# Sampling stage: ScalarE's window copies and row steps spread over the taps, and one row sum in four on GpSimd

### Which function is being tuned?

```python
def _mdcn(x, offset, mask, weight):        # DG, K, PAD = 4, 3, 1; K2 = 9
    ...
    py = hh[None, None, None, :, None] - PAD + ki[None, None, :, None, None] + dy
    px = ww[None, None, None, None, :] - PAD + kj[None, None, :, None, None] + dx
    ...
    v = gather(y0i, x0i) * ((1 - wy) * (1 - wx))[:, :, None] + gather(y0i, x0i + 1) * ((1 - wy) * wx)[:, :, None] + gather(y0i + 1, x0i) * (wy * (1 - wx))[:, :, None] + gather(y0i + 1, x0i + 1) * (wy * wx)[:, :, None]
    v = v * m[:, :, None]
    wr = weight.reshape(-1, DG, Cg, K2)
    return jnp.einsum('ogck,bgckhw->bohw', wr, v)
```

### What does the change do?

- The four window copies for the next pass are spread over taps 1, 3, 5 and 7, one each. The absolute value of the row distances moves from tap 4 to tap 2.
- The row sum of every fourth unit (the last quarter of each tap) is done by GpSimd, in three additions that depend on each other: two pairs of the five products, then the two pair sums, then the fifth product. VectorE writes that unit's product into buffers of its own (`prod_p`, two of them), and two buffers instead of three hold the other products.
- TensorE's transpositions wait for VectorE's sums and, in the second half, for GpSimd's as well. GpSimd's steps of the row weights are placed ahead of its sums of taps 1 and 6.

```diff
     QUARTERS = 4
     UNITS = QUARTERS * K2
+    DONE = (QUARTERS - 1) * K2
...
-        prod = [sb(f"prod{i}", [P, 4, SPAN]) for i in range(3)]
+        prod = [sb(f"prod{i}", [P, 4, SPAN]) for i in range(2)]
+        prod_p = [sb(f"prod_p{i}", [P, 4, SPAN]) for i in range(2)]
+        two, four = sb("two", [P, 2 * C, 2]), sb("four", [P, 2 * C])
...
-        BEFORE = {s_taps: 1, s_prod: 2, s_val: 3, s_v_ps: 1, s_valT: 1, s_fin: 1, s_fin_ps: 1}
-        FREE = {s_taps: 1, s_prod: 2, s_val: 3, s_v_ps: 3, s_valT: 3, s_out: 2, s_fin: 1, s_fin_ps: 1}
+        BEFORE = {s_taps: 1, s_prod: 2, s_val: 3, s_val_p: 2, s_v_ps: 1, s_valT: 1, s_fin: 1, s_fin_ps: 1}
+        FREE = {s_taps: 1, s_prod: 2, s_val: 3, s_val_p: 2, s_v_ps: 3, s_valT: 3, s_out: 2, s_fin: 1, s_fin_ps: 1}
...
+        def places(k, j, pt):
+            return val[pt][:, 2 * j:2 * j + 2, k % 2, :].rearrange("p b (r s) -> p r b s", r=2)
...
             def one(q, j, par):
-                pool.wait_ge(s_prod, UNITS * q + FREE[s_prod])
-                distances(pool, q + 1, 1 - par)
-                masked(pool, q + 1, 1 - par)
+                for k in range(K2):
+                    t = k // 2
+                    if k == 1:
+                        distances(pool, q + 1, 1 - par)
+                    if k == 6:
+                        masked(pool, q + 1, 1 - par)
+                    wait_apart(pool, s_prod, UNITS * q + QUARTERS * k + QUARTERS + FREE[s_prod], s_carrier)
+                    if k % 2 == 0:
+                        wait_apart(pool, s_v_ps, 2 * (TAPS2 * q + t - 1) + FREE[s_v_ps], s_carrier)
+                    of = prod_p[(K2 * par + k) % 2][:]
+                    each = of.rearrange("p a (s y) -> p (a s) y", y=WIN)
+                    pool.tensor_tensor(two[:], each[:, :, 0:2], each[:, :, 2:4], ALU.add).then_inc(s_two, 1)
+                    wait_apart(pool, s_two, K2 * q + k + 1, s_carrier)
+                    pool.tensor_tensor(four[:], two[:, :, 0], two[:, :, 1], ALU.add).then_inc(s_four, 1)
+                    wait_apart(pool, s_four, K2 * q + k + 1, s_carrier)
+                    pool.tensor_tensor(places(k, QUARTERS - 1, (TAPS2 * par + t) % 2),
+                                       four[:].rearrange("p (r b s) -> p r b s", r=2, b=2),
+                                       of.rearrange("p (r b) (s y) -> p r b s y", r=2, y=WIN)[:, :, :, :, WIN - 1],
+                                       ALU.add).then_inc(s_val_p, 1)
 
             passes(pool, one)
             pool.wait_ge(s_clear, done)
 
         @block.scalar
         def _(act):
-            def windows(q, j, par):
-
+            def window(q, j, par, g):
+
+                own = slice(g * W, g * W + W)
                 sh = act.value_load(shift_of[0:1, entry(q)], min_val=0, max_val=SHIFTS - 1)
-                act.wait_ge(s_rows[par], 16 * (j + 1))
-                wait_above(act, s_taps, UNITS * (q - 1) + FREE[s_taps])
-                for g in range(GRP):
-                    own = slice(g * W, g * W + W)
-                    src = rows[par][own, bass.ds(sh * WIN, XROWS), :].rearrange("p y c -> p c y")
-                    last = act.copy(win[par][own, g % 2, :, :], src)
-                last.then_inc(s_win, 1)
+                if g == 0:
+                    act.wait_ge(s_rows[par], 16 * (j + 1))
+                    wait_above(act, s_taps, UNITS * (q - 1) + FREE[s_taps])
+                last = act.copy(win[par][own, g % 2, :, :], rows[par][own, bass.ds(sh * WIN, XROWS), :].rearrange("p y c -> p c y"))
+                if g == GRP - 1:
+                    last.then_inc(s_win, 1)
 
...
-            def row_hats(q, par):
+            def row_distances(q, par):
                 flat = hat_y[par][:].rearrange("p n r -> p (n r)")
                 act.wait_ge(s_dist_y, q + 1)
                 act.activation(flat, flat, ACT.Abs).then_inc(s_abs_y, 1)
+
+            def row_hats(q, par):
+                flat = hat_y[par][:].rearrange("p n r -> p (n r)")
                 act.wait_ge(s_abs_y, q + 1)
                 act.activation(flat, flat, ACT.Relu, scale=-1.0, bias=ones[:, 0:1]).then_inc(s_raw_y, 1)
...
                     if k % 2 == 0 and k > 0:
                         for h in range(2):
                             copy_val(k // 2 - 1, TAPS2 * q + k // 2 - 1, h)
-                    if k == 5:
-                        windows(q + 1, j + par, 1 - par)
+                    if k % 2 == 1:
+                        window(q + 1, j + par, 1 - par, k // 2)
+                    if k == 2:
+                        row_distances(q + 1, 1 - par)
                     if k == 4:
                         row_hats(q + 1, 1 - par)
 
             act.wait_ge(s_zero, 1)
-            windows(0, 0, 0)
+            for g in range(GRP):
+                window(0, 0, 0, g)
+            row_distances(0, 0)
             row_hats(0, 0)
...
-            def weigh(u, U, par):
+            def weigh(u, q, par):
                 k, j = u // QUARTERS, u % QUARTERS
+                U, V = UNITS * q + u, DONE * q + (QUARTERS - 1) * k + j
                 dve.wait_ge(s_taps, U + 1 + FREE[s_taps])
-                dve.wait_ge(s_val, U - 2 + FREE[s_val])
+                if j < QUARTERS - 1:
+                    dve.wait_ge(s_val, V - 1 + FREE[s_val])
+                    to = prod[V_par(par, k, j)]
+                else:
+                    dve.wait_ge(s_val_p, K2 * q + k - 1 + FREE[s_val_p])
+                    to = prod_p[(K2 * par + k) % 2]
                 at = (k * NBLK + 2 * j) * GRP
                 hats = hat_y[par][:, at:at + 2 * GRP, :].rearrange("p (a g) y -> p a g y", g=2)
                 got = ps_t[u % 2][:].rearrange("p r (b s) -> p (r b) s", s=ROOM)[:, :, 0:SPAN]
-                dve.tensor_tensor(prod[u % 3][:].rearrange("p a (g c y) -> p a g c y", g=2, c=CG),
+                dve.tensor_tensor(to[:].rearrange("p a (g c y) -> p a g c y", g=2, c=CG),
                                   got.rearrange("p a (g c y) -> p a g c y", g=2, c=CG),
                                   hats.unsqueeze(3).to_broadcast([P, 4, 2, CG, WIN]), ALU.mult).then_inc(s_prod, 1)
...
-            def add_rows(u, U, T, pt):
+            def V_par(par, k, j):
+                return (DONE * par + (QUARTERS - 1) * k + j) % 2
+
+            def add_rows(u, q, par):
                 k, j = u // QUARTERS, u % QUARTERS
-                dve.wait_ge(s_prod, U + 1 + FREE[s_prod])
+                t = k // 2
+                if j == QUARTERS - 1:
+                    return
+                dve.wait_ge(s_prod, UNITS * q + u + 1 + FREE[s_prod])
                 if k % 2 == 0 and j == 0:
-                    dve.wait_ge(s_v_ps, 2 * (T - 1) + FREE[s_v_ps])
-                dve.tensor_reduce(val[pt][:, 2 * j:2 * j + 2, k % 2, :].rearrange("p b (r s) -> p r b s", r=2),
-                                  prod[u % 3][:].rearrange("p (r b) (s y) -> p r b s y", r=2, y=WIN), AX.X,
+                    dve.wait_ge(s_v_ps, 2 * (TAPS2 * q + t - 1) + FREE[s_v_ps])
+                dve.tensor_reduce(places(k, j, (TAPS2 * par + t) % 2),
+                                  prod[V_par(par, k, j)][:].rearrange("p (r b) (s y) -> p r b s y", r=2, y=WIN), AX.X,
                                   ALU.add).then_inc(s_val, 1)
...
 
             def turn(t, T, q, pt, h):
                 two = min(2, K2 - 2 * t)
-                pe.wait_ge(s_val, UNITS * q + QUARTERS * (2 * t + two - 1) + 2 * h + 2 + FREE[s_val])
+                k = 2 * t + two - 1
+                wait_apart(pe, s_val, DONE * q + (QUARTERS - 1) * k + 2 + h + FREE[s_val], s_carrier)
+                if h == 1:
+                    wait_apart(pe, s_val_p, K2 * q + k + 1 + FREE[s_val_p], s_carrier)
                 if t == 0 and h == 0:
...
```

More of the change, by code:

```diff
@@ L735, in sampling_phase @@
         s_prod = sem("prod")
-        s_val = sem("val")
+        s_val, s_val_p, s_two, s_four = sem("val"), sem("val_p"), sem("two"), sem("four")
         s_v_ps = sem("v_ps")
@@ L916, in begin @@
                 wait_apart(dve, s_hat_y, q + 1, s_carrier)
-                weigh(0, UNITS * q, par)
+                weigh(0, q, par)
             def one(q, j, par):
@@ L921, in one @@
                     if u + 1 < UNITS:
-                        weigh(u + 1, UNITS * q + u + 1, par)
+                        weigh(u + 1, q, par)
                     else:
                         begin(q + 1, 1 - par)
-                    t = u // QUARTERS // 2
-                    add_rows(u, UNITS * q + u, TAPS2 * q + t, (TAPS2 * par + t) % 2)
+                    add_rows(u, q, par)
                     if u == 5:
@@ L930, in one @@
                         add_image(q)
-                weigh(1, UNITS * (q + 1) + 1, 1 - par)
-                add_rows(0, UNITS * (q + 1), TAPS2 * (q + 1), TAPS2 * (1 - par) % 2)
+                weigh(1, q + 1, 1 - par)
+                add_rows(0, q + 1, 1 - par)
             def add_taps(q):
@@ L960, in _ @@
             begin(0, 0)
-            weigh(1, 1, 0)
-            add_rows(0, 0, 0, 0)
```

(6 more changed lines are left out.)

### What did one profiled run look like?

One profiled execution on the slowest core, in us unless ns is written; L12 is line 12 of the kernel. 1 busy time (PEld: TensorE's weight loads), 2 busy tenths in 40 slices (PEclk: granted clock), 3 DMA queues, 4 the chain that ended last, 5 costly groups with the idle time before them and its releaser, 6 DMA issues. The chain is left out here.

```text
span 4197.3 us, 85953 instructions
## 1 busy us (share of the span) xinstructions
PE 3074.1 (73%) x30776; PEld 1472.5 (35%) x30921; DVE 2565.3 (61%) x4225; ACT 1619.0 (39%) x2419; POOL 1421.4 (34%) x1212
## 2 busy tenths in 40 slices
PE   5994777777777589996321699999983988954485
PEld 3442444444444233343321122222221333343353
DVE  4775888887888656665433244444444888864364
ACT  1223565655656344442000244444431444410232
POOL 0001000100001056664777211111116776138674
PEclk9997899998999799996555899999995999965797
DMA  1113000000000000000110111111110000010113
GB/s 42 43 42 119 12 10 10 12 8 12 12 8 8 5 1 0 0 1 19 39 33 34 33 34 37 35 36 37 34 32 20 20 18 18 5 22 19 27 40 100
DMA packets 216451, 109.04 MB, mean 26 GB/s; under 512 B 188874, under 2 KB 192239, under 8 KB 216152
## 3 DMA queue, kind: packets, MB, share of 16 engines
q1 hardware_dynamic: 187624, 70.81, 6.9%
q0 software_dynamic: 28528, 34.01, 2.7%
HBM read 56.75 MB, written 51.02 MB: 26 GB/s over the span
## 5 line engine op out<-in xcount | busy, mean ns | idle before, releaser
L2192 DVE TENSOR_TENSOR l2e_h<-l2e_act,l2e_ps 114x512 f32<-114x512 f32 x432 | 297.2, 688 | 513.8 <-ACT l2e_act L2166 513.8
L989 PE MATMUL dcn_ps_t<-dcn_win,dcn_hat_x 64*32 64x160 f32 x18496 | 520.6, 336 | 106.0 <-DVE dcn_prod L902 78.9
L902 DVE TENSOR_TENSOR dcn_prod<-dcn_ps_t,dcn_hat_y 128x640 f32<-128x640 f32 x578 | 472.5, 817 | 169.6 <-PE dcn_ps_t L989 168.8
L2217 PE MATMUL l2e_ps<-l2e_xT,l2e_wi 64*114 64x512 f32 x1728 | 466.4, 631 | 0.7 <-ACT l2e_xT L2154 0.7
L911 DVE TENSOR_REDUCE dcn_val<-dcn_prod 128x128 f32<-128x640 f32 x577 | 466.7, 809 | 0.0
L989 PEld LDWEIGHTS dcn_ps_t<-dcn_win,dcn_hat_x 64*32 64x32 f32 x18496 | 312.4, 111 | 275.0 <-issue 266.1
L2166 ACT ACTIVATE l2e_act<-l2e_ps 114x512 f32<-114x512 f32 x432 | 257.9, 597 | 375.4 <-PE l2e_ps L2217 375.4
L1228 POOL DMA_INDIRECT l3a_got<-l_y_table,l3a_idx x256 | 278.7, 1089 | 104.6 <-issue 76.2
L843 ACT ACTIVATE dcn_hat_x<-dcn_ps_x,k_bias_x 128x512 f32<-128x512 f32 x290 | 197.6, 681 | 251.6 <-remote 237.1
L1795 POOL DMA_INDIRECT l_x_table<-l2d_put_x,l2d_idx x256 | 260.6, 1018 | 81.6 <-issue 81.6
L1320 DVE TENSOR_REDUCE l2a_negmax<-l2a_ps_m 128x1 bf16<-128x1024 f32 x128 | 156.9, 1225 | 177.4 <-PE l2a_ps_m L1493 177.4
(11 more groups left out here) (430 smaller groups left out, 5499.8 us busy)
## 6 DMA issues: line engine op xcount, KB each, us to landing
l2e_x<-l_x_table SPq DMA_DIRECT2D x144, 128.0 KB, 2.3
l_y_table<-l2e_y SPq DMA_DIRECT2D x72, 128.0 KB, 1.9
l_x_table<-dcn_zeros POOLq DMA_DIRECT2D x12, 512.0 KB, 9.5
l3e_x<-l_x_table SPq DMA_DIRECT2D x40, 132.0 KB, 2.3
dcn_rows<-rows_by_column SPq DMA_DIRECT2D x17, 256.0 KB, 2.6
front_xin<-in_x_dram SPq DMA_DIRECT2D x8, 512.0 KB, 4.1
rows_by_column<-front_yT SPq DMA_DIRECT2D x32, 128.0 KB, 2.1
l_y_by_token<-dcn_zeros POOLq DMA_DIRECT2D x8, 512.0 KB, 19.1
```

Of the source, the lines that this page charges most:

```text
L902: dve.tensor_tensor(prod[u % 3][:].rearrange("p a (g c y) -> p a g c y", g=2, c=CG), got.rearrange("p a (g c y) -> p a g c y", g=2, c=CG), ...
L989: last = pe.matmul(ps_t[u % 2][t * W:(t + 1) * W, r, b * ROOM:b * ROOM + SPAN], hat_x[pk][own, at * W:(at + 1) * W], win[par][own, :, :, a ...
L2192: dve.tensor_tensor(h[at][0:chunk, :], act1[c % 2][0:chunk, :], ps_3[c % 2][0:chunk, :], ALU.mult).then_inc(s_h, 1)
L2217: last = pe.matmul(ps[c % 2][0:chunk, :], wi[par][half, c * chunk:(c + 1) * chunk], xT[par][half, :], start=True, stop=True)
```

### How long did it take before?

| | |
|---|---|
| time, median of 3 (us) | 4206.25 (4204.6 to 4208.65) |
| profiled execution's own time (us) | 4199.12 |
| its span (us) | 4197.3 |
| granted TensorE clock, mean | 0.864 |
| busy over the span: TensorE, VectorE, ScalarE, GpSimd | 73%, 61%, 39%, 34% |
| sampling stage: products run from / to (us in the span) | 378.0 / 1419.8 |
| VectorE's idle time in it, waiting for the tap matmuls (us) | 167.5 in 130 waits |

### Did it help?

Faster: a run takes 2.3% less time than it did.

| | before | changed |
|---|---|---|
| time, median of 4 (us) | 4206.23 (4204.6 to 4208.65) | 4109.13 (4108.09 to 4112.8) |
| ratio, 95% interval | | 0.977 (0.9753 to 0.9787) |
| span of the profiled execution (us) | 4197.3 | 4106.9 |
| sampling stage, first to last product (us) | 378.0 to 1419.8 | 380.8 to 1331.6 |

The kernel became 97 us faster by the medians. The profiled executions differ by 90.4 us in their spans, and in them the sampling stage went from 1041.8 to 950.8 us, 91 us less: the whole difference lies in that stage. VectorE adds the weighted output to `acc`, ScalarE turns it into `fin`, TensorE transposes that, and VectorE adds it to the image. A `spread` is a matmul of TensorE into `dcn_ps_x` for the next tap's column weights, and is not the spreading of ScalarE's steps.

A forecast was written before the change was run, and what follows sets the result against it. VectorE was taken to set the pace in the sampling stage's dense stretches, with TensorE right behind. 4206 us minus 55 for the sums and 48 for the stall gave 4103, stated as 4105 us, range 4055 to 4160.

The forecast's parts named there:

- The stall: Sampling stage: spreading ScalarE's four window copies over four taps removes 3 of VectorE's 3.36 us idle per pass, about 48 us.
- The sums: Sampling stage: taking 144 of 577 row sums off VectorE cuts a unit from 1.46 to 1.36 us, about 55 us.
- One product in four waits for the sum just ahead of it: Sampling stage: one of the reasons given for estimating 1.36 us a unit; no size of its own.
- TensorE right behind VectorE: Dense stretches of the sampling stage: TensorE needs 1.22 us a unit, against 1.28 us for VectorE after the change.
- GpSimd's chain of 1.5 to 2.5 us stays off the path: Sampling stage: GpSimd's three additions finish in time, as transposes need the result about 3 us after the product.
- the way to slower that I had named: GpSimd's chain takes 6 us, TensorE waits at five transposes a pass: 240 us lost, near 4340 us; slower has chance 0.05.
- The two gains add: Sampling stage: 55 us from the sums and 48 us from the stall are both subtracted from 4206 us.

### Why was the prediction right in sum and wrong in both its terms?

The predicted 4105 us and the measured 4109.13 us agree, and so do direction and range. The sum was right because its two terms were off in opposite directions. The main cause of the outcome is the removed stall behind ScalarE's four window copies: with ScalarE's steps spread alone the kernel took 4128.2 us against 4203.44, 75 us of the total of 97. With only the four copies spread, one in each of taps 1, 3, 5 and 7, it took 4132.72 us against 4204.38. Before the change ScalarE, which works in program order, ran the four copies (5.02 us) ahead of a small copy that TensorE's next transposition needed, and TensorE and then VectorE stood still.

- **The stall, put at 3 us in each of 16 passes, 48 us.** The mechanism was right, the size was off. It measured 75 us, 70 of them in taps 6 and 7, 4.35 us a pass. I had counted only the one idle stretch of 3.36 us on VectorE, and rounded it down. Behind it TensorE ran for some 4 us at a mean granted clock of 0.60, where a unit's taps took 1.32 instead of 0.85 us, and VectorE waited again, which made the next two units 1.2 us longer together.
- **The sums, put at 0.1 us in each of 36 units and 16 passes, 55 us.** (The product is 57.6.) This is the step that failed: it took the pace of the dense stretches for that of the whole pass. On top of ScalarE's spread steps the sums brought 19 us by the times (4128.2 to 4109.13), 22 us by the ratios to the kernel before (0.9823 to 0.977). Alone, with the stall still there, they brought 9.5 us (4203.44 to 4193.94). The pace of a dense stretch was well estimated: 1.36 us a unit foreseen, 10.99 / 8 = 1.37 us measured. Wrong was to give that to all 36 units. Against the kernel with ScalarE's steps spread and every sum on VectorE, only taps 0, 4, 6 and 8 became faster, by 0.62, 0.60, 0.53 and 0.34 us; taps 2, 3 and 5 stayed within 0.03, and taps 1 and 7 lost 0.52 and 0.34. Taps 0 to 3, 16 of the 36 units, took 31.4 us with the sums moved and 31.5 without: nearly the whole gain of 1.3 us a pass lies in taps 4 to 8. In taps 1 and 2 the pass waits for the chain that finishes an image and then for TensorE, so what tap 0 gained, tap 1 gave back. The gain of tap 0 is also not one of every pass: it comes from the first pass of each loop turn, where that tap took 10.8 instead of 12.2 us, and in the second pass the tap took 0.1 us more. In the odd taps TensorE has an `output` on top of its two `spread` matmuls between the units, so VectorE, freed of a sum, waits 0.56 us before the third product instead. Why taps 1 and 7 lost was not settled by a run. In tap 7 the trace shows pauses within the first matmuls: in one pass of the changed kernel 12 weight loads began at 904.37 us and the other 20 of the unit at 904.99, with 0.45 us of idle between that nothing in the profile ends. How much of the loss they make up was not measured. GpSimd's two steps of the row weights also moved, to taps 1 and 6, and no run put them back alone.
- **One product in four waits for the sum just ahead of it, as VectorE's own sums have two product buffers instead of three.** True in the trace (1.57 us from the second to the third product of a tap, against 1.46), but worth nothing: with three buffers the kernel took 4110.95 us. The tap that gained 0.13 us was followed by one that waited longer.
- **TensorE right behind VectorE, at 1.22 us a unit against 1.28.** Half right. Leaving out 144 more sums on VectorE still brought 53 us (4056.46), half of the 105 us of work removed. After the change the two engines limit each other by turns: in 23 us of a dense stretch TensorE is busy 20.72 us and VectorE 21.11.
- **GpSimd's chain of 1.5 to 2.5 us stays off the path.** Right: 2.1 us from the end of the product to the last addition, 1.8 us ahead of the transposition, and without the three additions the kernel took 4109.5 us. So the way to slower that I had named did not come.
- **The two gains add.** Not quite. Alone they are 75 and 9.5 us, which makes 84.5, and together 94 to 97. With the sums but without the spread the wait behind the window copies grew from 58.3 to 71.4 us, and taps 6 and 7 took 19 us longer over 16 passes. ScalarE's four copies took as long as before (5.07 us), while the units around them became shorter.

### What carries over to other kernels?

- An engine that is far from busy over the stage (ScalarE, about 39 of 65 us a pass before the change) can still hold it up: a run of copies for the next pass, placed in one spot, held a small copy behind it for over 3 us. Spreading such work over the taps adds no copy (only three more register loads a pass) and was worth about four times what the sums brought that were taken off the busiest engine.
- Price a stall with what follows it, the units at the lower clock and the second wait, not with its idle time alone; and price work taken off the pacing engine tap by tap, since in the taps where another engine had its extra work the gain was zero here.
- When a sum of two estimates comes out right, run each part alone before believing either.

### What did the runs show of the hardware?

- GpSimd's additions: 647 ns for 256 elements, 400 ns for 128, and 529 ns for the 128 of the third addition, whose second operand is read at a step of five f32 values. The first two would give, as an estimate, about 1.9 ns an element and 0.15 us fixed, 0.25 / 128 and 0.40 - 0.25. They don't carry far: by them an addition of 1024 elements takes 2.13 us, and in another stage it took 2.46. The Trainium skill, "GPSIMD Engine Reference", section "Performance pitfalls for Q7 kernels", says that reads at a step of over 8 bytes cost about half as much again per element; the third addition, at 20 bytes, took a third longer than the second, at 8 bytes, so the trace agrees in direction. Its output is also laid out differently, and no run separated the two.
- VectorE's product, which reads one operand from PSUM and one from SBUF, took 820 ns with GpSimd adding beside it and 817 ns before. The same page, section "Key points", puts the contention of the two engines at VectorE instructions that read two operands from SBUF or run in a two-port mode; that no slowing shows in this trace fits it.
